# Expert biases of a mixture-of-experts layer: from a TensorE product to a ScalarE copy into the PSUM bank

## The edit

From block 24 on (`ON_PE`), TensorE leaves out the bias product. ScalarE copies the expert's row of a table of biases (`bias_tab`, 128 partitions by 16 x 352, loaded by 16 broadcast DMAs in blocks 4 to 19) into the PSUM bank two blocks ahead, once VectorE has read the bank, and the products accumulate onto it. ScalarE therefore loads the expert numbers too, in fours. TensorE loads them in fours as well (`load_experts`), at the head of the turn and ahead of blocks 4 and 8, instead of twelve at its head. The order of ScalarE's and VectorE's work in a block changes: SiLU ahead of the split of rows, rows split two blocks ahead instead of one, `hb` split one block behind instead of two. The table takes the place of the shared weights and of one buffer of transposed rows; near the end of the blocks the shared weights are therefore loaded and split a second time, into the room of experts that are done (`end_raw`, `w_end`). The loop has one turn less; the last full turn is unrolled.

```diff
+ON_PE = UNROLL * LATE_TURNS
+BIAS_LOAD_AT = 4
+END_LOADS = BLOCKS - LAST_BLOCKS - END_TURNS * UNROLL
+END_SPLIT_AT = {END_LOADS + 6 + 2 * i: i for i in range(ST)}
...
+        bias_tab = sb("bias_tab", [P, E * UP])
...
+        end_raw = sb("end_raw", [P, ST, 6 * P])
+        w_end = sb("w_end", [P, ST, 2, 6, P], f32r)
...
+            def load_biases(e):
+                if e == 0:
+                    sp.wait_ge(down_done, T1)
+                sp.dma_start(bias_tab[:, e * UP:e * UP + UP], be[e:e + 1, :].to_broadcast([P, UP])).then_inc(tab_loaded, 16)
...
+                    if isinstance(j0, int) and 0 <= j0 + k - BIAS_LOAD_AT < E:
+                        load_biases(j0 + k - BIAS_LOAD_AT)
+                    if isinstance(j0, int) and 0 <= j0 + k - END_LOADS < ST:
+                        i = j0 + k - END_LOADS
+                        sp.dma_start(end_raw[:, i], ws[i]).then_inc(end_loaded, 16)
...
 def block_up(j0, k, e, at, first):
-                nc.tensor.matmul(uv, one_expert[:, bass.ds(e, 1)].to_broadcast([BIAS_ROWS, P]), bias_parts[:],
-                                 start=True, stop=False)
+                on_pe = isinstance(j0, int) and j0 < ON_PE
+                if not on_pe:
+                    pe.wait_ge(seeded, j0 + (k + 1 - ON_PE))
+                else:
+                    nc.tensor.matmul(uv, one_expert[:, bass.ds(e, 1)].to_broadcast([BIAS_ROWS, P]), bias_parts[:],
+                                     start=True, stop=False)
...
 TensorE, blocks:
+                load_experts(0)
                 count = blocks_of(last)
                 for k in range(count):
+                    if k % 4 == 2 and k + 2 < count:
+                        load_experts(k + 2)
...
+            def seed_biases(j0, k, e):
+                act.wait_ge(hb_done, j0 + (k + 1))
+                copy(uv_ps[k % 2][:, 0:UP], bias_tab[:, bass.ds(e * UP, UP)]).then_inc(seeded, 1)
+            def split_end_w(i):
+                act.wait_ge(end_loaded, 16 * ST)
+                copy(W_END[0][:, i], end_raw[:, i].rearrange("p (s n) -> p s n", s=6)).then_inc(end_hi, 1)
...
 ScalarE, blocks:
                 for k in range(blocks_of(last)):
+                    if k in seeds and k not in experts:
+                        group = k - k % 4
+                        loaded = nc.values_load_multi_w_load_instructions(
+                            expert_nos[0:1, bass.ds(j0 + group + 2, 4)], engines=[mybir.EngineType.Activation], min_val=0,
...
+                    if not (first and k < 1):
+                        high_h(*moved(j0, k - 1), first)
+                    block_silu(j0, k, first)
+                    if not (last and k >= LAST_BLOCKS - 2):
+                        high_x(*moved(j0, k + 2), first)
                     if not (first and k < 2):
-                        high_h(*moved(j0, k - 2), first)
-                    if not (first and k < 3):
-                        weigh_before(j0, adds, k - 3, first)
-                    if not (last and k == LAST_BLOCKS - 1):
-                        high_x(*moved(j0, k + 1), first)
-                    block_silu(j0, k, first)
+                        weigh_before(j0, adds, k - 2, first)
+                    if k in seeds:
...
+                        seed_biases(j0, k, experts[k])
...
 VectorE, blocks:
-                    if not (first and k < 2):
-                        low_h(*moved(j0, k - 2))
-                    if not (last and k == LAST_BLOCKS - 1):
-                        low_x(*moved(j0, k + 1), first)
-                        weights_of(*moved(j0, k + 1))
+                    if not (first and k < 1):
+                        low_h(*moved(j0, k - 1))
                     block_hide(j0, k)
+                    if not (last and k >= LAST_BLOCKS - 2):
+                        low_x(*moved(j0, k + 2), first)
+                        weights_of(*moved(j0, k + 2))
```

More of the change, by code:

```diff
@@ L171 @@
 LATE_W = W_ITEMS - W_FRONT
-LATE_TURNS = 2
+LATE_TURNS, END_TURNS = 2, 1
 LATE_W_AT = {4 * m + 2 + half: (m, half) for m in range(LATE_W) for half in range(2)}
@@ L175 @@
 LATE_CHECK = 4
+ON_PE = UNROLL * LATE_TURNS
+BIAS_LOAD_AT = 4
+END_LOADS = BLOCKS - LAST_BLOCKS - END_TURNS * UNROLL
+END_SPLIT_AT = {END_LOADS + 6 + 2 * i: i for i in range(ST)}
+assert END_LOADS >= 4 * (T_ALL // P)
 assert all((e - (E - TOP_K)) * T_ALL >= P * (UNROLL * LATE_TURNS + LATE_CHECK) for e in W_ORDER[W_FRONT - ST:])
@@ L245, in postln_layer @@
     phase_a = ExitStack()
-    phase_b, phase_w, phase_z, phase_l = ExitStack(), ExitStack(), ExitStack(), ExitStack()
+    phase_b, phase_w, phase_z, phase_l, phase_s = ExitStack(), ExitStack(), ExitStack(), ExitStack(), ExitStack()
     def sem(name):
@@ L367, in postln_layer @@
         hb_lo = [sb(f"hb_lo{n}", [P, P], f32r) for n in range(2)]
-        sb("raw_end", [P, 2 * W_COLS - 2 * (2 * KD * P + HB + KD * P + P)])
         late_raw = sb("late_raw", [P, W_COLS], where=phase_l)
         phase_l.close()
+        sb("raw_end", [P, 2 * W_COLS - 2 * (2 * KD * P + HB + KD * P + P)])
         hidden = [sb(f"hidden{n}", [P, HT_TOK]) for n in range(2)]
@@ L373, in postln_layer @@
         h_lo = [sb(f"h_lo{n}", [P, HT_TOK], f32r) for n in range(2)]
-        X1T = [sb(f"x1T_{n}", [P, 2, KD, HT_TOK], f32r) for n in range(2)]
-        w_shared = sb("ws_hi_lo", [P, ST, 2, 6, P], f32r)
+        X1T = [sb("x1T_0", [P, 2, KD, HT_TOK], f32r), sb("x1T_1", [P, 2, KD, HT_TOK], f32r, phase_s)]
+        w_shared = sb("ws_hi_lo", [P, ST, 2, 6, P], f32r, phase_s)
         W = [w_shared[:, :, n] for n in range(2)]
+        phase_s.close()
+        bias_tab = sb("bias_tab", [P, E * UP])
         z_sb = [sb(f"z_sb{n}", [P, HALF, D], where=phase_z) for n in range(2)]
@@ L384, in postln_layer @@
         phase_b.close()
+        end_raw = sb("end_raw", [P, ST, 6 * P])
+        w_end = sb("w_end", [P, ST, 2, 6, P], f32r)
+        W_END = [w_end[:, :, n] for n in range(2)]
+        X1T_END = [X1T[0], sb("x1T_end", [P, 2, KD, HT_TOK], f32r)]
         fin_x = [sb(f"fin_x{n}", [P, HALF, D]) for n in range(HALVES)]
@@ L387, in postln_layer @@
         fin_y = [sb(f"fin_y{n}", [P, HALF, D]) for n in range(HALVES)]
-        x1T_late = [sb(f"x1T_late{n}", [P, KD, HT_TOK]) for n in range(HALVES - HC1 - 2)]
+        x1T_late = [sb(f"x1T_late{n}", [P, KD, HT_TOK]) for n in range(HALVES - HC1 - 1)]
         fin_stats = sb("fin_stats", [P, HALVES, HALF, 6])
@@ L501, in postln_layer @@
         y_set = sem("y_set")
+        seeded = sem("seeded")
+        tab_loaded = sem("tab_loaded")
+        end_loaded = sem("end_loaded")
+        end_hi = sem("end_hi")
+        end_lo = sem("end_lo")
         fin_loaded = [sem(f"fin_loaded{n}") for n in range(HALVES)]
@@ L527, in raw_x1T, with x1T_at, weights_at @@
         def raw_x1T(hc):
-            if hc == HC1 + 1:
-                return X1T[hc % 2][:, 1].bitcast(fp32), x1T_loaded[hc % 2], 16 * (hc // 2 + 1)
             if hc < HC1 + 1:
                 return x1T_raw[hc % 2], x1T_loaded[hc % 2], 16 * (hc // 2 + 1)
-            return x1T_late[hc - HC1 - 2], late_loaded[hc - HC1 - 2], 16
+            return x1T_late[hc - HC1 - 1], late_loaded[hc - HC1 - 1], 16
+        def x1T_at(hc):
+            return (X1T if hc < HC1 + 1 else X1T_END)[hc % 2]
+        def weights_at(T):
+            return W if T < T1 else W_END
         def rows_of(flat, hc):
             rows = flat[hc * HT_TOK:hc * HT_TOK + HT_TOK]
-            if hc == HC1 + 1:
-                return rows.rearrange("(q p) d -> p q d", p=P)
             return rows.rearrange("(p q) d -> p q d", q=HALF)
         def in_order(src, dst, hc):
-            if hc == HC1 + 1:
-                return src[:], dst
             return (src[:].rearrange("p k (t q) -> p k q t", q=HALF), dst.rearrange("p k (q t) -> p k q t", q=HALF))
@@ L567, in by_blocks @@
                 body(UNROLL * turn, turn == 0, False)
-            with eng.Fori(0, BLOCKS // UNROLL - LATE_TURNS) as turn:
+            with eng.Fori(0, BLOCKS // UNROLL - LATE_TURNS - END_TURNS) as turn:
                 body(UNROLL * turn + LATE_TURNS * UNROLL, False, False)
+            for turn in range(BLOCKS // UNROLL - END_TURNS, BLOCKS // UNROLL):
+                body(UNROLL * turn, False, False)
             body(BLOCKS - LAST_BLOCKS, False, True)
@@ L576, in adds_by_turns @@
                 body(UNROLL * turn, a_turn * turn, turn == 0, False)
-            with eng.Fori(0, BLOCKS // UNROLL - LATE_TURNS) as turn:
+            with eng.Fori(0, BLOCKS // UNROLL - LATE_TURNS - END_TURNS) as turn:
                 body(UNROLL * turn + LATE_TURNS * UNROLL, a_turn * turn + a_turn * LATE_TURNS, False, False)
+            for turn in range(BLOCKS // UNROLL - END_TURNS, BLOCKS // UNROLL):
+                body(UNROLL * turn, a_turn * turn, False, False)
             body(BLOCKS - LAST_BLOCKS, a_turn * (BLOCKS // UNROLL), False, True)
@@ L744, in load_blocks @@
                         sp.wait_ge(xb_used, j0 + (k - 3))
```

(90 more changed lines are left out.)

## The program it belongs to

```python
def expert_step(y, params):
    W1, B1, W2, B2, W3, B3, c = params
    h = jax.nn.silu(xf @ W1.T + B1) * (xf @ W3.T + B3)   # xf (4096, 256), W1 (176, 256)
    out = h @ W2.T + B2
    return (y + c[:, None] * out, None)
y, _ = jax.lax.scan(expert_step, y0, (w1, b1, w2, b2, w3, b3, cw.T))       # 16 experts
z = jax.nn.silu(xf @ ws1.T + bs1) * (xf @ ws3.T + bs3) @ ws2.T + bs2       # shared expert
x = _layernorm(x + y + z)
```

## The kernel as it stood

| | |
|---|---|
| median of 3 runs | 1158.77 us (1156.36 to 1159.4) |
| profiled execution: its time, its span | 1154.33 us, 1152.6 us |
| mean granted TensorE clock | 0.962 |
| busy share: TensorE, weight loads, VectorE, ScalarE, GpSimd | 89%, 72%, 70%, 59%, 65% |
| 660 to 1050 us (blocks): TensorE busy | 364.53 of 390 us |
| 1085 to 1152 us (behind the blocks): TensorE busy | 38.72 of 67 us |

### One profiled run, no edit

How to read it: one execution, slowest core, us unless ns; L and a number is a source line. 1 busy time by engine, 2 the same in 40 slices (tenths; PEclk the granted TensorE clock), 3 DMA queues, 4 the chain that set the end, 5 groups by cost and what they waited for, 6 DMA issues and landing times.

```text
span 1152.6 us, 28144 instructions
## 1 busy us (share of the span) xinstructions
PE 1028.0 (89%) x7821; PEld 830.0 (72%) x7822; DVE 804.9 (70%) x2619; ACT 674.7 (59%) x1672; POOL 749.0 (65%) x677
## 2 busy tenths in 40 slices
PE   8899899989999988788889999999999999999972
PEld 4546465646565644488878999998998999998962
DVE  8686878787878878477667665666666565656586
ACT  3567666666676656563456555555555555555535
POOL 4224468787888888777336666666656666666476
PEclk9899999999999999899999999999999999999986
DMA  6724245555454554578466766776767676767793
GB/s 183 214 82 112 98 140 175 158 171 156 167 160 167 154 177 139 174 241 277 166 161 129 124 109 110 117 115 109 117 109 118 109 115 111 115 108 117 155 380 137
DMA packets 133904, 172.17 MB, mean 149 GB/s; under 512 B 19216, under 2 KB 112448, under 8 KB 133568
## 3 DMA queue, kind: packets, MB, share of 16 engines
q1 hardware_dynamic: 89104, 108.32, 32.1%
q0 software_dynamic: 39024, 54.29, 26.9%
q10 hardware_dynamic: 5696, 8.55, 2.3%
HBM read 69.62 MB, written 78.17 MB: 128 GB/s over the span
## 4 chain that ended last, share of the span: by engine, by line
PE 68%; DVE 16%; issue 5%; ACT 5%; DMA 4%; POOL 1%; SPq 1%; ACTq 0%; POOLq 0%; DVEq 0%
PE psum L1073 17%; PE psum L812 9%; PE psum L1099 7%; PE psum L854 5%; PE psum L1102 4%; PE psum L842 4%; PE psum L827 4%; DVE rowmax L1510 4%; PE psum L1060 4%; PE psum L1069 3%; PE psum L1085 2%; PE psum L1086 2%; ACT probs L1176 2%; PE psum L829 1%; DMA stack_q<-shift_l 1%
## 5 line engine op out<-in xcount | busy, mean ns | idle before, releaser
L1176 ACT ACTIVATE probs<-psum 128x512 f32<-128x512 f32 (+2 forms) x384 | 186.4, 530 | 121.3 <-PE psum L842 119.4
L1510 DVE TENSOR_REDUCE rowmax<-psum 128x1 f32<-128x512 f32 (+3 forms) x352 | 212.0, 633 | 62.2 <-PE psum L829 60.0
L2058 POOL DMA_INDIRECT xs_d<-x1p,index x192 | 204.0, 1063 | 51.4 <-issue 44.6
L1073 PE MATMUL psum<-we_hi_lo,xb_hi 128*128 x828 | 230.0, 359 | 0.0
L1841 DVE TENSOR_TENSOR xb_lo<-psum,xb_hi 128x256 fp32r<-128x256 f32 x207 | 87.9, 425 | 128.4 <-ACT xb_hi L1167 128.1
L2130 POOL DMA_INDIRECT z_d<-y_sb,tokens x69 | 107.4, 1556 | 83.7 <-ACT y_sb L1363 49.1
L2130 POOL DMA_INDIRECT x_d<-y_sb,tokens x69 | 107.4, 1556 | 73.9 <-issue 44.3
L1363 ACT ACTIVATE y_sb<-psum,combine 128x256 f32<-128x256 f32 x207 | 98.3, 475 | 97.0 <-PE psum L1102 92.3
L1073 PEld LDWEIGHTS psum<-we_hi_lo,xb_hi 128*128 128x128 f32 x828 | 148.8, 196 | 0.7
L827 PE MATMUL psum<-stack_k,stack_q 96*128 96x256 bf16 (+3 forms) x512 | 139.5, 312 | 10.9 <-DMA stack_k<-k_l 5.1
L1970 POOL TENSOR_SCALAR_AFFINE_SELECT probs<-probs 128x512 f32<-128x512 f32 x128 | 88.0, 688 | 78.6 <-ACT probs L1176 76.4
(11 more groups left out here) (215 smaller groups left out, 2599.9 us busy)
## 6 DMA issues: line engine op xcount, KB each, us to landing
xb<-xs_d SPq DMA_DIRECT2D x207, 138.0 KB
stack_q<-q_h SPq DMA_DIRECT2D x48, 128.0 KB
stack_k<-k_h SPq DMA_DIRECT2D x45, 128.0 KB
w_raw<-in_we SPq DMA_DIRECT2D x9, 608.0 KB, 4.2
xT_raw<-in_xT SPq DMA_DIRECT2D x9, 512.0 KB
stack_q<-q_m SPq DMA_DIRECT2D x32, 128.0 KB
stack_k<-k_m SPq DMA_DIRECT2D x32, 128.0 KB
x_res<-in_x SPq DMA_DIRECT2D x8, 512.0 KB, 3.7
```

The source lines that it names most:

```text
L1073: last = nc.tensor.matmul(uv, (xb_hi, xb_lo)[a][k % 2][:, d, :], w_flat[:, bass.ds(at + b * W_COLS + d * UP, UP)], start=False, stop=d == ...
L1176: nc.scalar.activation(probs[kt][:, heads[0]:heads[0] + n, :], st[f % ST_BANKS][:, 0:n * width].rearrange("p (h t) -> p h t", h=n), ACT.Ex ...
L1510: nc.vector.reduce_max(rowmax[gpar][:, heads[0]:heads[0] + n, qt], src, AX.X).then_inc(sm_free, 1)
L2058: nc.gpsimd.indirect_dma_start(out=xs_d[:, :], out_offset=bass.IndirectOffsetOnAxis(ap=index[tp][:, n:n + 1], axis=0), in_=x1p[tp][:, n // ...
```

## Expected

The prediction took TensorE to set the pace in the routed blocks, one every 2.18 us. Gains of 29 and 15 us, 44 us, less 6 us given back: 1158.8 - 44 + 6 = 1121 us, range 1103 to 1142.

## On the chip

Run time went up by 0.56%.

The changed kernel takes 1163.33 us (median of 17 runs, 1159.71 to 1175.56) against 1158.2 us before: 1.0056 times the time, 95% interval 1.0036 to 1.0075. It is slower by about 5 us, where 38 us less was forecast. The profiled execution took 1168.27 us, so its trace lies somewhat above the median.

What follows compares the result with a forecast made beforehand.

Steps and rivals of the forecast that it cites:

- The bias product off TensorE: Routed blocks: one product of 352 columns, 0.16 us, removed from TensorE's path in each of 183 blocks, 29 us gained.
- TensorE's loads of expert numbers in fours: Head of each turn: half of TensorE's standstill of about 2.0 us hides behind queued products; 15 turns give back 15 us.
- a ring over the two engines: ScalarE and VectorE per block: hb_hi, low parts, product, table copy, next hb_hi, 1.83 us, under TensorE's new 2.02 us.
- GpSimd's adds: Blocks: 1.555 us plus 0.67 us idle, 2.2 us; most of the idle time taken as waiting on the block, not a floor.
- ScalarE's own loads of expert numbers: ScalarE, three times a turn: about 0.65 us for four numbers, within the 6 us given back.
- Table loads: First two turns: loading the bias table may cost a few us, within the 6 us given back.
- The end stage even: End stage: counted as even, neither gain nor loss.
- The way to a slower kernel that the prediction named: Blocks: ring and ScalarE's loads at 2.45 us instead of about 2.35, 18 us slower, 1177 us; chance of slower 0.07.

## Afterwards

### Why the prediction was wrong

The forecast was 1121 us, 38 us less; the kernel takes 1163.33 us, 5 us more. The main cause is the new order of ScalarE's and VectorE's work, for which the forecast had no price of its own: with the old order put back alone the kernel took 1127.14 us, 36 us less. Point by point:

- **The bias product off TensorE, 29 us: right.** Undisturbed blocks went from 2.18 to 2.00 us, 0.18 x 183 = 33 us.
- **TensorE's loads of expert numbers in fours, half of each standstill of 2.0 us hidden, 15 us: not in the new order.** Putting the twelve back at the head alone made the changed kernel 11 us slower, so the split does help. But the standstills of TensorE take 2.7 us a turn after the change (a turn of twelve blocks took 26.70 us with ScalarE's loads taken away, 23.99 us with all taken away), as much as what a turn before held beyond its twelve blocks: 28.96 - 12 x 2.18 = 2.8 us. In the old order the fours did gain: with it put back, TensorE's weight loads for a block's first products waited 17.6 us for "issue" in 14 turns, against 28.3 us before and 34.0 us in the changed kernel.
- **The new order of ScalarE's and VectorE's work: this is the step that failed.** The prediction worked out a ring over the two engines (high part of `hb`, two low parts, product, table copy, next high part) of 1.83 us under TensorE's 2.02 us, saw "little room", and gave back 6 us for it, ScalarE's loads, GpSimd's adds and the table together. A ring that is shorter than the pace cost nothing here only where nothing disturbed it: with all loads of expert numbers taken away, the same order ran at 2.00 us a block; with them, at 2.35 us (28.22 / 12). Before, VectorE's product was ready 1.29 us ahead of TensorE's transposes of it; after, 0.21 us (medians of 168 blocks), so each delay passes on. The chain of after shows the ring that binds, and it runs over TensorE: transposes, high part, two low parts, product, next transposes; from the start of the transposes to the end of the next product it took 1.8 us. With the old order put back alone, bias copy and all loads kept, the slack is 1.10 us again and the kernel 36 us faster: 26.0 us of it in the 14 turns (395.1 to 369.1), 7.6 in the first 24 blocks (76.5 to 68.9), 2.9 in the last 15 (34.2 to 31.3). Without the new order the change would have been 2.6% faster than the kernel before, close to the forecast. Which move of the order does it was not tried: `hb` split ahead of SiLU, rows split two blocks ahead, or the place of the table copy, which moved with them.
- **ScalarE's own loads of expert numbers, 0.65 us for four, priced with all else at 6 us: too low.** Without them the kernel took 1141.39 us, 22 us less. In the trace a load of four took 1.2 us on ScalarE (0.33 us on TensorE) and left ScalarE idle for 0.94 us, three times a turn. These 22 us and the 36 us of the order overlap, since the order is what exposes the loads; they do not add up.
- **Table loads, "a few us in the first two turns": about right alone, but the stretch lost 16.2 us.** With two of sixteen rows loaded the time fell by 5.6 us. Most of the rest is again the order: TensorE waited 16 us for three blocks' rows (3 us before), which stand in SyncE's queue behind the late expert weights, and these wait until the weights before them are split. With old order and two rows the first 24 blocks took 63.5 us instead of 76.5 (60.3 before). That the order acts there by a later split was read from the trace and not tried by itself.
- **GpSimd's adds, taken as no floor: right.** With no loads of expert numbers the blocks ran at 2.00 us and GpSimd kept up.
- **The end stage even: off by 3.9 us**, in the last 15 blocks. The second split of the shared weights stands there, but with the old order put back, split included, 2.9 of the 3.9 us were gone.
- **The clock: no term.** Of the 10.3 us that the 14 turns gained, nearly all is TensorE's clock: turns of before that ran at the full clock took 28.1 to 28.4 us, those of after 28.2 us.
- **The way to a slower kernel that the prediction named, ring and ScalarE's loads together at 2.45 us a block, is the kind of thing that happened.** But 2.45 does not follow from its own terms: 1.83 us and a quarter of 0.65 us make 1.99 us.

The Trainium skill, page "DMA: Bandwidth & Descriptors", section "Latency and other measured facts", gives a floor of about 600 ns for a `tensor_load` and says that the compiler unrolls four times by default. This kernel has one such instruction for four numbers on either engine; the trace does not agree with that floor on TensorE, where one took 0.33 us, and ScalarE's 1.2 us lie above it. The Trainium skill's page "TensorE: Matmul & The Clock Gate", section "Architectural detail: the array is 16× 32×32, not 1× 128×128", gives TensorE a queue of 64 and ScalarE a strict queue of 8. No run here measures a depth.

### What to carry to other kernels

When a change reorders engines that meet in every block, compare not only the length of the new ring with the pace but the slack at each meeting, before and after: read from the timeline when the one engine is done and when the other starts. In this kernel slack is what hid loads of registers, and work that was taken off the busiest engine came back as exposed delays because the same edit used the slack up. Price a load of registers on an engine that sits in the ring for itself, however seldom it comes: here ScalarE stood idle for 0.94 us at each, and 0.51 us of each came back when ScalarE's loads were taken out (1.52 us a turn, three loads).

### What the hardware showed

- A load of four register values held ScalarE idle for 0.94 us (the 128x352 copy ended at 811.06, the next copy began at 812.00); the load itself took 1.2 us there and 0.33 us on TensorE (medians of one execution).
- Twelve numbers at the head of a turn held TensorE's weight loads for 2.0 us in the old order (32.1 us in 16 standstills) and for 2.8 us in the new one (35.9 us in 13). Not all of it is loading: at one head of the kernel before, the three loads ended at 1043.75 us, and register arithmetic went on until the next product at 1044.84 us.
- In the kernel before, the last three blocks load four numbers at their head (one load, from 1070.17 to 1070.53 us, beside queued products), and TensorE went on without a stop: from the last product down of the block before to the next bias product 0.25 us, as in the middle of a turn (timeline of TensorE before).

```profile
1070.84 0.40 PE L1102 MATMUL psum<-we_hi_lo,hb_hi 128*128 x2
1071.09 0.32 PE L1069 MATMUL psum<-bias_parts,one_expert 96*128 96x352 bf16 x1
```

- The granted clock over the 14 turns was 0.97 with standstills of 2.0 us (before) and of 2.8 us (twelve loads at the head), and 1.00, all at 2.4 GHz, in the kernels that load in fours or not at all. In the kernel before, two transposes of rows behind one such standstill took 0.43 us in the chain of waits and not the usual 0.22 us; the granted clock from 785 to 787 us was 0.50, the lower level, 1.2 GHz.
